# Ungated expert stage: rows of all five indexed blocks summed by TensorE, rows of the seven fixed blocks through memory

## The diff under test

The number of blocks that stay in SBUF in the ungated stage goes from 4 to 5, and that of the stored ones from 8 to 7. The scaled weights of the late blocks get one more column. The buffer of the transposed one-hot matrices moves from the tile `mm_wr` to `mm_wo`, which is idle in this stage. The gated stage keeps its code.

```diff
@@ Router @@
-        self.late = k.sb(ctx, tag + "late", [TP, NTILE, NOVER - 1])
+        self.late = k.sb(ctx, tag + "late", [TP, NTILE, NOVER])
@@ experts @@
-    LATE = 0 if plan.dense(plan.n_sets - 1) else 4
+    LATE = 0 if plan.dense(plan.n_sets - 1) else NOVER
     STORED = plan.n_blocks - LATE
     RETURN = STORED * CAP
@@ program @@
             flat = mw.wr[:, :, :, :].rearrange("p c i n -> p (c i n)")
-            n_late = NOVER - 1
+            flat_o = mw.wo[:, :, :].rearrange("p c n -> p (c n)")
+            n_late = NOVER
             edges = [n_late * n for n in (0, D, D + NTILE * CAP, D + NTILE * CAP + GT)]
             late = (flat[:, edges[0]:edges[1]].rearrange("p (i d) -> p i d", d=D),
                     flat[:, edges[1]:edges[2]].rearrange("p (i t n) -> p i t n", i=n_late, t=NTILE),
-                    flat[:, edges[2]:edges[3]].rearrange("p (i n) -> p i n", i=n_late))
+                    flat_o[:, 0:edges[3] - edges[2]].rearrange("p (i n) -> p i n", i=n_late))
```

## The program it belongs to

```python
t = h2.reshape(-1, d)
logits = t @ gate_w.T + gate_b
top_val, top_idx = jax.lax.top_k(logits, TOPK)      # TOPK = 2 of E = 8
score = jax.nn.softmax(top_val, axis=-1)
cw = jnp.zeros((T, E), t.dtype).at[jnp.arange(T)[:, None], top_idx].add(score)
for e in range(E):
    he = jax.nn.gelu(t @ w1[e].T + b1[e], approximate=False)
    ye = he @ w2[e].T + b2[e]
    out = out + cw[:, e:e + 1] * ye
return x + out.reshape(b, n, d)
```

## Where the time went without the edit

| | |
|---|---|
| median of 3 executions | 430.62 us (430.47 to 432.64) |
| profiled execution | 431.6 us |
| span of its slowest core (core 0) | 429.8 us (the eight: 423.3 to 429.8) |
| mean granted TensorE clock, by core | 0.970 to 0.980 |
| TensorE matmul busy | 384.7 us, 90% |
| VectorE busy | 271.5 us, 63% |
| ScalarE busy | 215.5 us, 50% |
| GpSimd busy | 168.7 us, 39% |

### One profiled run, no edit

The page is one execution under the profiler, slowest core; times in us unless marked ns, Lnnn a source line. Parts: engine busy times, 40 slices in busy tenths (PEclk is TensorE's granted clock), DMA queues, the critical chain, the costliest instruction groups (busy, mean ns, idle before and its releaser), DMA issues. The chain is left out here.

```text
span 429.8 us, 9369 instructions; the slowest of 8 cores (423.3 to 429.8 us)
## 1 busy us (share of the span) xinstructions
PE 384.7 (90%) x3614; PEld 306.8 (71%) x3614; DVE 271.5 (63%) x632; ACT 215.5 (50%) x489; POOL 168.7 (39%) x138
## 2 busy tenths in 40 slices
PE   0829998888999999996999999999899988999993
PEld 0726687567989889855665656569768858999993
DVE  3677973675674562245679999959577575673403
ACT  1665664634344334243599676756156571554530
POOL 3000450309688778151128123230015242676460
PEclk9966999999999999999899999999999998999999
DMA  7931999995678881011302000000089610386021
GB/s 166 233 91 37 312 309 327 331 332 202 239 267 282 324 310 62 19 39 38 137 0 74 2 0 2 0 2 0 5 285 329 260 33 2 113 258 229 21 45 46
DMA packets 14865, 61.91 MB, mean 144 GB/s; under 512 B 4059, under 2 KB 8348, under 8 KB 10596
## 3 DMA queue, kind: packets, MB, share of 16 engines
q1 hardware_dynamic: 11764, 45.23, 33.2%
q0 software_dynamic: 2784, 15.92, 11.0%
q10 hardware_dynamic: 272, 0.16, 0.1%
HBM read 58.95 MB, written 2.29 MB: 142 GB/s over the span
## 5 line engine op out<-in xcount | busy, mean ns | idle before, releaser
L977 POOL TENSOR_TENSOR ex_f<-ex_f 128x768 bf16<-128x768 f32 (+3 forms) x58 | 98.4, 1723 | 55.4 <-DMA ex_f<-ex_w_dram 19.8
L1538 PE MATMUL PS<-ex_f,ex_hid 128*124 128x192 f32 x300 | 57.7, 336 | 0.0
L1538 PEld LDWEIGHTS PS<-ex_f,ex_hid 128*124 128x124 f32 x300 | 47.7, 186 | 3.6 <-issue 1.0
L1474 PE MATMUL PS<-ex_xg,ex_f 128*128 128x124 bf16 x228 | 39.6, 217 | 0.0
L1475 PE MATMUL PS<-ex_xg,ex_f 128*128 128x124 bf16 x228 | 39.6, 219 | 0.0
L1625 ACT ACTIVATE ex_sg<-PS 128x372 f32<-128x372 f32 x38 | 18.3, 480 | 42.4 <-PE PS L1486 42.4
L1476 PE MATMUL PS<-ex_xg,ex_f 128*128 128x124 bf16 x228 | 39.5, 215 | 0.0
L1758 DVE TENSOR_TENSOR ex_hid<-ex_sg,PS 128x372 f32<-128x372 f32 x26 | 14.0, 540 | 39.2 <-ACT ex_sg L1625 39.1
L62 PE MATMUL PS<-ident 128*128 128x256 bf16 x189 | 27.5, 288 | 7.1 <-PEq L1366 3.3
L1636 ACT ACTIVATE ex_hid<-PS,ex_f 128x124 f32<-128x124 f32 (+1 forms) x78 | 22.6, 386 | 13.7 <-PE PS L1486 13.7
L1609 ACT ACTIVATE ex_xg<-PS 128x496 bf16<-128x496 f32 x25 | 14.6, 584 | 29.2 <-PE PS L1446 29.2
(11 more groups left out here) (390 smaller groups left out, 974.6 us busy)
## 6 DMA issues: line engine op xcount, KB each, us to landing
ex_f<-ex_w_dram SPq DMA_DIRECT2D x10, 1728.0 KB, 14.2
ex_f<-ex_w_dram SPq DMA_DIRECT2D x8, 1155.0 KB, 20.9
mm_wr<-mm_wr_dram SPq DMA_DIRECT2D x1, 2304.0 KB, 38.8
mm_wr<-emb_dram SPq DMA_DIRECT2D x6, 352.0 KB, 12.5
mm_wi<-mm_wi_dram SPq DMA_DIRECT2D x2, 1024.0 KB, 44.5
ex_returned<-ex_y SPq DMA_DIRECT2D x21, 93.0 KB
mm_wo<-mm_wo_dram SPq DMA_DIRECT2D x1, 1728.0 KB, 44.2
mm_wg<-mm_wg_dram SPq DMA_DIRECT2D x2, 768.0 KB, 32.3
```

What stands on the lines that cost most here:

```text
L977: return e.tensor_tensor(self.rest_of(w, cols), self.f[:, w % self.slots, cols], self.high(w, cols), ALU.subtract)
L1474: pe.matmul(y_, eb.high(w, c), xs[0], start=(at == 0), stop=False)
L1538: ins = pe.matmul(to, hid[:, r, part, t], weight(c), start=begin, stop=end)
```

## Timing with the edit

Slower: a run takes 0.62% more time than it did.

The changed kernel is slower: 433.89 us as the median of 8 executions (431.9 to 435.9) against 431.03 us for the kernel before in the same comparison, a ratio of 1.0062 with a 95% interval of 1.0033 to 1.0090. A second comparison on one chip (11 executions of the changed kernel, 22 of the one before) gave 1.0078 (1.0050 to 1.0105). The ratios leave out executions in which one die ran some per cent longer at a lower granted clock; the median of 431.03 us still holds one of them, of 484.32 us.

What follows compares the result with a forecast made beforehand. TensorE was taken to bound the ungated expert stage; transposes 0.47, scatter matmuls 0.98 and stall 0.45 us, together 1.9 us, on 430.6 gave 432.5 us, range 431.3 to 433.9.

Steps and rivals of the forecast that it cites:

- What binds: Ungated expert stage: TensorE's gapless matmul chain sets the length; whatever TensorE gets there moves the end one for one.
- three scatter matmuls: Group ahead of the last down projection: present two blocks take 1.95 us, so the third adds 0.98 us.
- the three transposes: Added on TensorE for the first block with indexed weights: priced by the present ones at 0.47 us.
- the wait in front of them: Behind the third bias matmul: first transposes write the bank VectorE still reads for the bias; 0.45 us of stall charged.
- What goes away: One store of 124 rows and its wait: six fetches start about 4.7 us sooner, which buys nothing, being already in time.
- The rival: Final additions held by the last fetch on most executions' slowest core: about 3 us freed, ending at 429.5; no own chance.
- Extra work on VectorE and ScalarE: Additional masks on VectorE (0.5 to 1.1 us) and the copy on ScalarE fall into idle time.
- 430.6 plus 1.9 gives 432.5 us: Whole kernel: 1.9 us of added TensorE work and stall put on 430.6 us gives the forecast 432.5 us.
- within 0.5%: Whole kernel's time against before: chance 0.56, beside 0.40 for slower and 0.04 for faster by over 0.5%.

## Review

### Why the prediction was right in its mechanism and low in its size

**What binds.** It said that TensorE's chain sets the length of the ungated stage and that whatever is added there moves the end one for one. That held: with the three scatter matmuls of the moved block left out the stage became 0.97 us shorter, with all of TensorE's added work left out (transposes too) it was back at its old 67.34 us and the kernel at a ratio of 1.0010 (0.9987 to 1.0032) to the one before.

**The main cause.** The kernel became slower because TensorE, which on an undisturbed core runs this stage without a gap up to its last matmul, has to sum one more block: its stage takes 69.11 us instead of 67.34, 1.77 us more. The price has three parts. The three scatter matmuls cost 0.97 us (predicted 0.98), the three transposes 0.32 us, and the wait in front of them 0.47 us; for these last two 0.92 was predicted, as 0.47 and 0.45, and 0.79 measured. The wait is there because the first transposes moved directly behind the third bias matmul, into the bank that VectorE was still reading; issuing them behind the down projection of the same step took the 0.47 us away.

**What goes away.** It said that the earlier fetches buy nothing. That held too: they start 3.9 us sooner in the stage (4.7 was predicted), and with the fetches held back 3.3 us against that, the stage took the same 69.11 us. VectorE starts the additions only behind the copy of the last block, which waits for TensorE. The rival, a last fetch that holds the final additions, happened on one of eight cores before (0.75 us), which was not the slowest; there the last fetch landed 5.5 us after its start instead of the usual 4.0.

**Extra work on VectorE and ScalarE.** It was put into idle time. It stayed there: without TensorE's share, but with the added mask and copy on VectorE, the stage kept its old length. ScalarE's added copy was left out in that run and never removed alone; the three parts above add up to 1.76 of the 1.77 us, which leaves it nothing.

**The step that failed** is the last: "430.6 plus 1.9 gives 432.5 us", with "within 0.5%" as the likeliest outcome. The measured ratios, 1.0062 (1.0033 to 1.0090) and 1.0078 (1.0050 to 1.0105), put the loss at 2.7 and 3.4 us, at the upper edge of the range; that 433.89 us still lies inside the stated 431.3 to 433.9, by 0.01 us, is luck. The sum was that of one core's chain, and it fits the average core: the mean of all eight spans rose by 1.96 +- 0.2 us. But the metric is the slowest of eight, and the spread of the spans grew with it (standard deviation 1.75 to 2.24 us), which adds a microsecond or more (the slowest cores' mean rose by 3.3 +- 0.5 us) that no term of the sum stood for.

The excess is not spread evenly. In the second comparison one core averaged 431.1 us and was the slowest in 7 of 11 executions, 2.8 us above the mean of the other seven and at about their granted clock (0.975 against 0.974 to 0.977); before, no core averaged more than 427.2 us. With the fetches held back the same core averaged 428.3 us. A part of it was seen: in each of the five profiled executions with fetches that start sooner, one core of eight ended its stage about 1.0 to 1.7 us late, with one or two gaps of some 0.45 us in TensorE's last up projections that no semaphore explains; in the three with fetches at or near their old place (24 cores) no core had such a gap. The spread goes the same way: with TensorE's share left out but the sooner fetches kept it was 2.16 us against 1.84 us before, with later transposes and held fetches 1.89. Five cores of 40 against none of 24 makes the sooner fetches suspect and does not prove it. The gaps cost 1.2 us on the core that was 2.8 us too slow on average, and a kernel that had them on one core still came out at a ratio of 1.0010. Much of the spread also arises ahead of this stage, which the cores of the eight profiled executions enter between 350.9 and 358.6 us. Whether the excess comes from the gaps stays open.

The page of the Trainium skill "Runtime: NRT & Kernel Launch", section "Instruction fetch mechanics", says that a sequencer fetches its own program in 16 KiB blocks over a DMA queue of its own. The trace agrees on the block, with 29 packets and 0.48 MB in the larger instruction queue (q8), 16.6 KB each. The gaps and that queue go together in time: on the five cores with gaps its last packet within the stage starts 60 to 63 us into it, on 57 of the 59 others 55.5 to 59 us into it, which is about where the gaps lie on the five. But no packet of it falls into a gap, TensorE resumes 2 us or more before the packet, and one core whose packet started as late as 61 us had no gap. So that TensorE waits for a late block is not shown.

### What to carry to other kernels

Where TensorE is what ends last, as here, work moved to it from memory costs its full length; the move can pay only where a transfer ends last. Before making such a move, look at the additions that consume the transfer and ask how long before them it landed: here the last one landed about a microsecond before its use on the slowest core, and one store off the path was exchanged for 1.77 us of matmuls, transposes and waiting on the one engine that had no idle time. And when work moves forward by one step, look at what it now stands behind: the same transposes cost 0.32 us behind a down projection and 0.79 us behind a matmul whose bank another engine had yet to read.

### What the runs showed of the hardware that was not expected

The stage repeats to 0.02 us from core to core and chip to chip (67.34 us in two kernels, 69.11 in two, and 68.64 in two that ran on different chips), while the median of whole executions needs 11 of them for an interval of +-0.28%. A difference of half a microsecond can be read from two landmarks in one trace though no timing would show it. The slowest core, on the other hand, is made by irregularities: on core 0 of the profile before the stage took 69.01 us, 1.67 more than on core 4, so that its span of 429.8 us hid the regular length.

Most of these irregularities are TensorE's clock at the start of the stage. On that core the granted clock was 0.55 from 356.20 to 359.80 us, a mean over TensorE's two levels of 1.2 and 2.4 GHz, after TensorE had stood idle for 2.11 us waiting for VectorE, and the first down projection (line 1514) took 3.59 us. On core 4 of the same execution the clock was 1.00 and the same matmuls took 2.05 us. Of the 64 cores profiled, ten were granted less than 1.00 in the first 3.6 us of the stage (0.53 to 0.98), and their stages were 0.16 to 1.67 us too long, the longest where the clock was lowest. All ten had waited 1.98 to 2.40 us in one piece in the 5 us before, but so had five cores that kept 1.00. A lower clock at that place came only behind such a wait, then, though not behind each one, and it came in kernels with sooner and with later fetches alike.

Other delays are not bound to one engine: they came as gaps of 0.45 us on TensorE at a granted clock of 1.00, and as 1.6 us on ScalarE.
